# A third buffer for one batch of x per pair, laid over the staging tile of B, in a Strassen-tiled mixture kernel

**Profile.** The page is one execution under the profiler, slowest core; times in us unless marked ns, Lnnn a source line. Parts: engine busy times, 40 slices in busy tenths (PEclk is TensorE's granted clock), DMA queues, the critical chain, the costliest instruction groups (busy, mean ns, idle before and its releaser), DMA issues.

```text
span 1380.2 us, 25102 instructions
## 1 busy us (share of the span) xinstructions
PE 1360.9 (99%) x10056; PEld 1097.9 (80%) x10056; DVE 874.5 (63%) x1434; ACT 433.0 (31%) x641; POOL 63.1 (5%) x126
## 2 busy tenths in 40 slices
PE   6999999999999999999999999999999999999999
PEld 5787787877877878778778888888888888888887
DVE  5882754626726637456178867776677766777764
ACT  4544324333343243233334422222122221222220
POOL 1200102002002010020000000000000000000000
PEclk9999999999999999999999999999999999999999
DMA  7315434243352254432457866666666656666651
GB/s 252 123 62 167 149 112 135 69 154 116 122 161 92 77 166 134 145 115 71 161 171 245 301 235 221 231 218 212 223 214 235 228 211 211 221 232 226 221 198 62
DMA packets 164467, 238.11 MB, mean 173 GB/s; under 512 B 11646, under 2 KB 128254, under 8 KB 162814
## 3 DMA queue, kind: packets, MB, share of 16 engines
q1 hardware_dynamic: 159902, 233.41, 49.4%
q0 software_dynamic: 3840, 1.97, 0.6%
q10 hardware_dynamic: 608, 1.11, 0.2%
HBM read 156.76 MB, written 77.59 MB: 170 GB/s over the span
## 4 chain that ended last, share of the span: by engine, by line
PE 94%; DMA 3%; DVE 1%; SPq 1%; issue 0%; ACT 0%; DVEq 0%
PE chain_a L1202 25%; PE bank_a L1177 23%; PE bank_bc L1177 19%; PE chain_c L1202 13%; PE chain_b L1202 6%; PE bank_bc L1137 4%; PE bank_bc L1123 4%; DMA x_in<-in_x 2%; DVE w_f L800 0%; DMA w_f<-in_L_ffn_A 0%; DVE out_u L856 0%; DVE w_f L757 0%; DVE w L821 0%; SPq L293 0%; DVE b_turned L790 0%
## 5 line engine op out<-in xcount | busy, mean ns | idle before, releaser
L1202 PE MATMUL chain_a<-w,op 128*128 128x512 f32 x1536 | 363.9, 389 | 0.0
L1177 PE MATMUL bank_a<-slot,w 128*128 128x512 f32 x1536 | 360.8, 392 | 0.9 <-issue 0.5
L1202 PEld LDWEIGHTS chain_a<-w,op 128*128 128x128 f32 x1536 | 288.3, 188 | 59.9
L1177 PEld LDWEIGHTS bank_a<-slot,w 128*128 128x128 f32 x1536 | 285.7, 188 | 62.7 <-issue 2.3
L1177 PE MATMUL bank_bc<-slot,w 128*128 128x512 f32 x1152 | 266.1, 390 | 0.0
L1177 PEld LDWEIGHTS bank_bc<-slot,w 128*128 128x128 f32 x1152 | 215.6, 188 | 51.0 <-issue 6.5
L1202 PE MATMUL chain_c<-w,op 128*128 128x512 f32 x768 | 184.5, 389 | 0.0
L1202 PEld LDWEIGHTS chain_c<-w,op 128*128 128x128 f32 x768 | 144.1, 188 | 29.9
L952 DVE TENSOR_TENSOR io<-chain_a,io 128x512 f32<-128x512 f32 x128 | 88.3, 690 | 120.9 <-PE chain_a L1202 120.9
L764 DVE TENSOR_TENSOR slot<-b,slot 128x1024 fp32r<-128x1024 f32 x32 | 39.2, 1225 | 174.6 <-ACT slot L599 174.6
L667 ACT ACTIVATE op<-p 128x512 fp32r<-128x512 f32 x96 | 57.3, 629 | 294.2 <-DVE p L914 231.6
(11 more groups left out here) (59 smaller groups left out, 860.4 us busy)
## 6 DMA issues: line engine op xcount, KB each, us to landing
x_in<-in_x SPq DMA_DIRECT2D x64, 512.0 KB, 4.5
p<-h_dram SPq DMA_DIRECT2D x32, 1024.0 KB, 7.9
gt<-g_dram SPq DMA_DIRECT2D x256, 128.0 KB
io<-in_x SPq DMA_DIRECT2D x32, 1024.0 KB, 5.4
out<-io SPq DMA_DIRECT2D x31, 1024.0 KB, 3.9
h_dram<-out_t SPq DMA_DIRECT2D x96, 256.0 KB, 2.3
h_dram<-out_u SPq DMA_DIRECT2D x8, 1024.0 KB, 5.4
b_stage<-in_L_ffn_B SPq DMA_DIRECT2D x8, 512.0 KB, 4.1
```

Of the source, the lines that this page charges most:

```text
L1177: last = nc.tensor.matmul(up_bank(j, m), w7[j][:, a, c, m * P:(m + 1) * P], o[:, b, c % 2, :], start=(first and c == 0 and i == 0), stop=( ...
L1202: last = nc.tensor.matmul(chain_of(q, j), o[:, a, kt, :], w[:, b, kt, :], start=(first and kt == 0 and i == 0), stop=(kt == HK - 1 and i = ...
```

**Starting point.**

| what | value |
| --- | --- |
| time, median of 3 (lowest to highest) | 1381.3 us (1381.17 to 1381.53) |
| the profiled execution: its own time | 1381.88 us |
| the profiled execution: its span | 1380.2 us |
| granted TensorE clock over the span | 1.0 |
| PE busy | 1360.9 us (99%) |
| PEld (weight load, overlaps PE) busy | 1097.9 us (80%) |
| DVE busy | 874.5 us (63%) |
| ACT busy | 433.0 us (31%) |
| loads `x_in<-in_x`, 64 of 512 KB: median from issue to landing | 4.5 us |

**Reference program.**

```python
y = jnp.einsum('bct,bcd->bdt', x, w_cond[cond])          # x: (128, 64, 1024)
xf = y.reshape(-1, 1024)                                 # 8192 rows
scores = xf @ Wr.T                                       # 64 experts
top_vals, top_idx = jax.lax.top_k(scores, 16)
gates = jax.nn.softmax(top_vals, axis=-1)
G = zeros.at[arange(N)[:, None], top_idx].set(gates)
h = jnp.einsum('nd,krd->nkr', xf, A)                     # rank 16
out = x + 2.0 * jnp.einsum('nkr,kdr->nd', h * G[:, :, None], B).reshape(x.shape)
```

**Patch.** From the second pair on, batch 2 of a pair is loaded to a tile of its own, `x_third`. It lies at the address of `b_stage`, where rows of B are staged until VectorE has turned them (`turn_b`), and its load is issued right behind the stores of the turned rows. The other seven batches go round the two places of `x_in` in the order 0, 1, -, 0, 1, 0, 1, 0. The order of the loads moves accordingly, and VectorE's first combination of a pair, whose output `s1` covers the same addresses, waits until batch 2 has been conditioned.

```diff
             with ExitStack() as s_ctx:
                 b_stage = sb(s_ctx, "b_stage", [P, KPM, P])
+
                 b_turned = sb(s_ctx, "b_turned", [P, QS, Q, DC])
+            with ExitStack() as v_ctx:
+                x_third = sb(v_ctx, "x_third", [P, TILES, 2 * P])
             s1 = sb(u_ctx, "s1", [P, HK, G])
...
-        x_landed = [sem(f"x_landed{i}") for i in range(2)]
+        x_landed = [sem(f"x_landed{i}") for i in range(3)]
...
+        X_PLACE = [[k % 2 for k in range(STEPS8)]] + [[0, 1, 2, 0, 1, 0, 1, 0]] * (UPAIRS - 1)
...
+        def x_rows_at(r, k):
+            place = X_PLACE[r][k]
+            return x_third if place == 2 else x_in[:, place, :, :]
+
+        def x_loads(r, k):
+
+            place = X_PLACE[r][k]
+            return sum(a.count(place) for a in X_PLACE[:r]) + X_PLACE[r][:k + 1].count(place)
+
+        def x_before(r, k):
+
+            return max([0] + [STEPS8 * a + b + 1 for a in range(r + 1) for b in range(STEPS8)
+                              if (a, b) < (r, k) and X_PLACE[a][b] == X_PLACE[r][k]])
...
             def load_x(r, k):
-                n = STEPS8 * r + k
-                if n >= 2:
-                    sp.wait_ge(y_ps, n - 1)
+                if x_before(r, k) > 0:
+                    sp.wait_ge(y_ps, x_before(r, k))
+                if X_PLACE[r][k] == 2:
+
+                    sp.wait_ge(bt_out, r + 1)
...
-                sp.dma_start(x_in[:, k % 2, :, :],
+                sp.dma_start(x_rows_at(r, k)[:, :, :],
                              x_rows[g * G:(g + 1) * G, pair * 2 * P:(pair + 1) * 2 * P]
-                             .rearrange("(t p) d -> p t d", p=P)).then_inc(x_landed[k % 2], 16)
+                             .rearrange("(t p) d -> p t d", p=P)).then_inc(x_landed[X_PLACE[r][k]], 16)
...
                 if more:
                     store_b(q + 1)
+                    load_x(q + 1, 2)
                 for m in range(HK):
                     store_h(q, 4, m)
                 if not more:
                     load_down_weights(4)
                 store_u(q)
                 if more:
-                    load_x(q + 1, 2)
                     load_x(q + 1, 3)
+                    load_x(q + 1, 4)
                     store_gates(q)
                 else:
                     load_down_weights(5)
                 for m in range(2):
                     store_h(q, 6, m)
                 if more:
-                    load_x(q + 1, 4)
                     load_x(q + 1, 5)
...
                     if half == 0:
 
                         dve.wait_ge(bt_stored, 16 * QS * (q + 1))
+                        dve.wait_ge(y_ps, STEPS8 * q + 3)
...
-                pe.wait_ge(x_landed[k % 2], 16 * (4 * r + k // 2 + 1))
+                pe.wait_ge(x_landed[X_PLACE[r][k]], 16 * x_loads(r, k))
...
-                                                    x_in[rs, k % 2, t, c * P + f * C:c * P + (f + 1) * C],
+                                                    x_rows_at(r, k)[rs, t, c * P + f * C:c * P + (f + 1) * C],
```

**After the run.** Run time stayed within half a per cent, down by 0.25%.

| | before | after |
| --- | --- | --- |
| time, median (lowest to highest), 14 executions each | 1381.16 us (1380.39 to 1382.7) | 1377.7 us (1377.1 to 1379.15) |
| ratio to before, 95% interval | | 0.9975 (0.9967 to 0.9983) |
| the profiled execution: its own time | 1381.88 us | 1377.72 us |
| the profiled execution: its span | 1380.2 us | 1376.0 us |
| PE busy | 1360.9 us | 1360.7 us |

The change makes the kernel 3.5 us faster; by the interval, 2.3 to 4.6 us (0.0017 and 0.0033 of 1381.16). TensorE's work is the same, so what went is idle time. These are TensorE's waits over the whole span of the kernel after; the earlier trace rows is the one of before that answers to the line on `x_in`. Columns: us in total, times, longest us.

A forecast was written before the change was run, and what follows sets the result against it. TensorE, busy for 99% of the span, was taken to set the time; removing four waits before batch 2, 2.7 us together, from 1381.3 gave 1378.6 us, in a range of 1377.7 to 1380.4.

The forecast's parts named there:

- What bounds is TensorE, and only its idle time counts: Whole kernel: TensorE is busy for 99% of the span, so only what shortens its idle time counts.
- The four waits before batch 2 go: Four pairs from 292 to 572 us: issuing batch 2's load some 25 us earlier removes TensorE's waits, 2.7 us.
- They come to 2.72 us, so 1378.6 us: Waits before batch 2: four loads, 7.50 + 7.55 + 7.31 + 6.80, less 4 x 6.61 us of matmuls; 1381.3 - 2.7 us.
- the line that the prediction drew between faster and unchanged: Whole kernel's time: faster by over 0.2% had chance 0.45, within 0.2% 0.51, slower 0.04.
- The waits of a timed run may be shorter than the recorded ones: Whole kernel: the profiled execution took 0.6 us longer than the median, so timed waits, and the gain, may be smaller.
- The wait does not move to batch 3: Batch 3's load, in batch 2's old issue slot, lands in 7.5 us at 299.5, ahead of its start about 301.3.
- The way to slower that was named: Batch 3's load, sharing engines with batch 4, takes about 10.3 us, 1 too long in seven pairs: 1385.6 us; slower 0.04.

The follow-up runs named there:

- the second trace of the change: The changed kernel run again without any edit, beside the other experiments; against the kernel before 1377.72 us, ratio 0.9969 (0.9957 to 0.998), its traced execution 1378.9 us.

**Why the prediction was right in its direction and small in its size.**

The main cause: TensorE sets the time, and before the change it stood idle before batch 2 of a pair (the third of the eight loads of x that a pair needs) in four of seven pairs, 2.9 us in all, because that batch's 512 KB load was issued right behind a 1 MB store of `out_u` and took 6.8 to 7.5 us in these four, where the products beside it last 6.6. In the other three it took 6.3 to 6.4 and was just in time. The change issues the load some 26 us earlier, where it takes a median of 3.8 us, and the idling is gone: 1381.16 to 1377.7 us, ratio 0.9975 (0.9967 to 0.9983).

- "What bounds is TensorE, and only its idle time counts": right. PE was busy 1360.9 us before and 1360.7 after; the span fell by 4.2 us.
- "The four waits before batch 2 go": right. No wait on x is left between 100 and 760 us. With the third place kept but the load issued at its old position, the kernel took 1381.8 us (ratio 1.0002, 0.9993 to 1.0012): the early issue is what pays.
- "They come to 2.72 us, so 1378.6 us": the term was too small. It took a wait as the load's time less the 6.61 us of products under it. That length holds (6.59 to 6.61 us in the four pairs), but in each pair TensorE started 0.04 us after the landing, and a start that nothing holds up comes 5.68 to 5.71 us after that of the 24 matmuls ahead of it (in the kernel after), 0.07 us before their recorded end. Both were left out of the sum. The recorded idle times are 0.94, 0.99, 0.76 and 0.24, 2.93 us, and by the starts of batch 2 in the two traces the four pairs gained 3.14 us.
- "1378.6 us, in a range of 1377.7 to 1380.4": the timed gain is 3.5 us, with an interval of 2.3 to 4.6 that holds 2.7 as well as 3.1, so the sum was low only in its point: the time came out 0.9 us shorter than forecast, 0.1 of which is the median of before (1381.3 then, 1381.16 now). The measured 1377.7 us lies on the lower end of the range, and that the range held is in part luck. The point also fell on the other side of 0.2%, the line that the prediction drew between faster and unchanged, though the larger chance was given to unchanged; the interval, a gain of 0.17 to 0.33%, leaves the side open.
- "The waits of a timed run may be shorter than the recorded ones", from a profiled execution 0.6 us above the median: no run bears it out; the gains timed were 3.5 us, and 3.8 us beside the experiments (1381.49 to 1377.72), not under the recorded 2.9. The waits seem to differ from execution to execution: with the third place kept and the load issued late, a profiled execution of 1380.12 us showed waits of 1.7 us, where the median was 1381.8. The kernel before spread from 1379.18 to 1385.49 us in 19 executions, the changed kernel from 1376.67 to 1378.9 and the one with the store moved from 1377.36 to 1378.01 in six each. The two longest of before, 1384.23 and 1385.49, had a granted clock of 0.999 and 0.998 where the other 17 had 1.0, so the upper end of that spread may not be waiting alone. Each kernel with a late load has one trace, so how its waits vary is not shown directly.
- "The wait does not move to batch 3": right. Its load, supposed to take 7.5 us, took 6.3 to 8.0 us in the seven pairs, and landed 1.3 to 2.9 us ahead of use, where 1.8 us were forecast. The way to slower that was named, a batch 3 that takes about 10.3 us and is late in all seven pairs, did not come about; no load of the trace took longer than 8.3 us between 100 and 700 us.
- What was not asked: why the load takes 7.5 us. The prediction began the load's story where batch 0 frees the place, as if the place were what made it late. With two places as before, and only the store of `out_u` moved behind the loads of batches 2 and 3, the load was issued as soon after batch 0 as before, landed in 3.4 to 5.2 us in the seven pairs (6.3 to 7.5 with the store ahead of it), and the kernel took 1377.66 us (ratio 0.9969, 0.9958 to 0.9981). The third place is one way past the store; moving one line is another, and gives as much.

The Trainium skill says in "DMA: Bandwidth & Descriptors", section "Queues, rings and completion order", that each of the 16 transfer engines takes the descriptors of one ring in order. The traces agree: in the pair at 292 us the load took 7.5 us behind the 1 MB store and 3.5 us ahead of it, while the store went from 5.2 to 8.0 us.

The rest of the 4.2 us of span is not explained by the change. The 0.7 us at the start are chance: in five traces the first uninterrupted run of products begins between 49.62 and 50.52 us, the changed kernel having both ends. The stop of TensorE inside a product ahead of the second pair stays open; it is shown last.

**What to carry to other kernels.**

When a load lands just too late, look first at what was issued to the same queue right ahead of it: here a 1 MB store that nobody was waiting for cost the load 1.2 to 4.0 us in each of seven pairs, and moving it behind the loads gave as much as another buffer did. A further buffer pays only by the earlier issue that it permits, so ask where in the queue's program the load will stand. Where the idle time to be won is a few us of one trace, take it as one draw of a wait that may vary, and count it by when the work behind it starts: here that gave 3.14 us where the recorded idle times gave 2.93.

**What the runs showed of the hardware.**

TensorE stopped inside a product, two matmuls after its start, where the program has nothing to wait for. The timeline of the kernel before:

```profile
116.41 0.73 PE L1177 MATMUL bank_a<-slot,w 128*128 128x512 f32 x2
117.61 4.60 PE L1177 MATMUL bank_a<-slot,w 128*128 128x512 f32 x19 [0.47 <-issue]
```

The kernel with the third place and the late load stopped at the same product, for 0.71 us:

```profile
116.67 0.73 PE L1199 MATMUL bank_a<-slot,w 128*128 128x512 f32 x2
118.11 4.15 PE L1199 MATMUL bank_a<-slot,w 128*128 128x512 f32 x17 [0.71 <-issue]
```

In the two traces of the change there is no such stop at this product, and with the store moved its 24 matmuls took 5.96 us, 0.2 us more than the 5.74 of the change. So at this product the stop went with the late loads in these five traces, and may be part of the gain. But stops are not tied to late loads: the second trace of the change, with its loads in time, has one of 0.70 us ahead of a product of the second half, put down to nothing either:

```profile
769.89 2.99 PE L1224 MATMUL chain_a<-w,op 128*128 128x512 f32 x12 [0.70 <-issue]
```

What ended these stops the profile does not show, and no run was made on them.
